# Reordered loads, statistics, fills and first projections at the start of a window-attention kernel

## What was changed

The second half of ScalarE's loads (tables, bias, identity blocks) goes to SyncE's queue, between image 0 and image 1, with a semaphore of its own. On VectorE the statistics of image 1 come behind the weights, and so do ScalarE's bias copies. `yw_hi` and `yw_lo` of units 0 and 1 are written by GpSimd in the first block. The projections of units 0 and 1 rotate over four banks. The memsets of `kblk` move from VectorE to GpSimd, `o_t` and `loc` are zeroed at their borders alone, slot 1 of the fills comes later, and the waits are for the tiles that are needed.

```diff
@@ first block @@
-                     (ident[:], ident_d), (mask[:], mask_d), (negmask[:], negmask_d), (pick[:], pick_d),
-                     (vpool[:], vpool_d), (flip[:], flip_d),
-                     (bias_raw[:], bias_t), (bias_nraw[PIX:P], bias_n),
-                     *((q1[s][PIX:P, i, :], eyes_d) for s in range(2) for i in range(2)),
-                     *((kz_lo[s][g][PIX:P, i, :], eyes_d) for s in range(2) for g in range(2) for i in range(2)),
+                     (ident[:], ident_d),
                      (vec(BSTAT, PIX, P), b_static.rearrange("(p a) -> p a", a=1))]
...
+            later = [(mask[:], mask_d), (negmask[:], negmask_d), (pick[:], pick_d), (vpool[:], vpool_d), (flip[:], flip_d),
+                     (bias_raw[:], bias_t), (bias_nraw[PIX:P], bias_n),
+                     *((q1[s][PIX:P, i, :], eyes_d) for s in range(2) for i in range(2)),
+                     *((kz_lo[s][g][PIX:P, i, :], eyes_d) for s in range(2) for g in range(2) for i in range(2))]
...
-                for b in range(3):
-                    load_x(b)
+                load_x(0)
+                for dst, src in later:
+                    sp.dma_start(dst, src).then_inc(s_wb, 16)
+                load_x(1)
+                load_x(2)
                 sp.wait_ge(s_ylo, 2)
                 load_x(3)
+                sp.wait_ge(s_wb, 16 * len(later))
@@ GpSimd @@
+                pool.wait_ge(s_ylo, 1)
+                for s in range(2):
+                    for src, dst in ((slab_hi, yw_hi), (slab_lo, yw_lo)):
+                        pool.tensor_copy(dst[s][:].rearrange("p w (r c) -> p w r c", r=WS),
+                                         windows(src[0], s)).then_inc(s_zero, 1)
@@ ScalarE: these lines move from ahead of the weights to behind them @@
+                act.wait_ge(s_wb, 16 * len(later))
                 act.wait_ge(s_zero, ZEROED)
                 for slot in range(2):
                     for hh in range(2):
                         act.activation(shift[slot][hh][0:PIX, :], bias_raw[0:PIX, hh, :], ACT.Copy).then_inc(s_bias, 1)
                 act.activation(bias_q[PIX:P], bias_nraw[PIX:P], ACT.Copy).then_inc(s_bias, 1)
@@ VectorE @@
                 channel_moments(0)
                 coefficients(0)
-                channel_moments(1)
...
                     dve.tensor_copy(eye2[half], ident[half, half])
+                channel_moments(1)
+                dve.wait_ge(s_bias, 5)
+                for hh in range(2):
+                    dve.tensor_tensor(bias_lo[PIX:P, hh, :], bias_raw[0:PIX, hh, :], shift[0][hh][0:PIX, :], ALU.subtract)
                 channel_moments(2)
@@ second block @@
+            def projection_bank(n, g):
+                return (ps_p, ps_2[0], ps_2[1], ps_o[0])[(6 * n + g) % 4] if n < 2 else ps_p
...
@@ SyncE @@
                 load(2)
-                sp.wait_ge(s_blank, BLANKS)
+                sp.wait_ge(s_blanked, 1)
                 block_keys(0, 0)
-                sp.wait_ge(s_blanked, BLANKED)
                 copy_hi_queries(0, 0)
+                sp.wait_ge(s_blanked, 5)
                 copy_keys(0, 0)
                 copy_queries(0, 0)
-                sp.wait_ge(s_blank, 2 * BLANKS)
+                sp.wait_ge(s_blanked, BLANKED)
                 block_keys(1, 1)
@@ TensorE @@
-                    bank_ = ps_p
-                    if g == 0:
-                        pe.wait_ge(s_yw, 2 * n + 2)
+                    bank_ = projection_bank(n, g)
+                    if g == 0 and n >= 2:
+                        pe.wait_ge(s_yw, 2 * n - 2)
...
-                    if n < UNITS and past(6 * n + g):
-                        pe.wait_ge(s_lo, 6 * n + g)
+                    back = 6 * n + g - (3 if n < 2 else 0)
+                    if n < UNITS and past(back):
+                        pe.wait_ge(s_lo, back)
...
+                pe.wait_ge(s_blank, 2)
                 for w in range(UW):
                     max_scores(0, 0, w)
                 pe.wait_ge(s_max, UW)
                 turn_maxima()
+                pe.wait_ge(s_blank, 2 * BLANKS)
@@ GpSimd @@
-                for part in (*o_t, *loc):
-                    pool.memset(part[:].rearrange("p r f g -> p (r f g)"), 0.0).then_inc(s_blanked, 1)
                 for slot in range(2):
+                    pool.memset(kblk[slot][0:PIX], 0.0).then_inc(s_blanked, 1)
                     for g in range(2):
                         pool.memset(kz_hi[slot][g][:], 0.0).then_inc(s_blanked, 1)
                         pool.memset(kz_lo[slot][g][0:PIX], 0.0).then_inc(s_blanked, 1)
-                for n in range(3):
-                    if n == 2:
-                        pool.wait_ge(s_proj, 7 * n - 8)
-                    for part in range(2):
-                        window_order(n, n, part)
+                    if slot == 0:
+                        for part in (*o_t, *loc):
+                            pool.memset(ap(part, WS * WQ, 0, P, 0, [[WG, WS * PH], [WG - 1, 2]]), 0.0).then_inc(s_blanked, 1)
+                        pool.wait_ge(s_proj, 6)
+                        for part in range(2):
+                            window_order(2, 2, part)
@@ VectorE: fill(slot) without its memset, in two parts @@
+                fill_keys(0)
+                for g in range(GL):
+                    lo_parts(0, 0, g)
+                block_queries(0, 0, range(FOUR))
+                fill_queries(0)
+                for g in range(GL):
+                    lo_parts(1, 1, g)
                 for w in range(UW):
                     maxima(0, w)
                 max_operand(0, 0)
+                fill_keys(1)
+                fill_queries(1)
```

More of the change, by code:

```diff
@@ L133, in build, with windows @@
         slab_lo = [tile(mid, f"slab_lo{i}", [P, WS + 2, WP], F16) for i in range(2)]
+        yw_hi = [tile(mid, f"yw_hi{i}", [P, UW, PIX], F16) for i in range(2)]
+        yw_lo = [tile(mid, f"yw_lo{i}", [P, UW, PIX], F16) for i in range(2)]
         gn = tile(mid, "gn", [P, B, 9], F32)
+        def windows(part, s):
+            c0 = 1 + UC * (s % 2)
+            return part[:, 1:1 + WS, c0:c0 + UC].rearrange("p r (w c) -> p w r c", w=UW)
         def slab_rows(k):
@@ L169, in build @@
             s_w = sem("weights_loaded")
+            s_wb = sem("tables_loaded")
             s_x = [sem(f"x_half_loaded{i}") for i in range(2 * B)]
@@ L266, in _ @@
                 pool.wait_ge(s_zero, ZEROED + 8)
+                pool.wait_ge(s_ylo, 1)
[3 more added lines that the diff above has]
+                                         windows(src[0], s)).then_inc(s_zero, 1)
+                pool.wait_ge(s_zero, ZEROED + 12)
             @block.scalar
@@ L288, in _ @@
                 act.wait_ge(s_w, LOADED)
[L289 to L293, removed]
                 for n in range(TAPS):
@@ L318, in _ @@
                 last.then_inc(s_shi, 1)
+                act.wait_ge(s_wb, 16 * len(later))
+                act.wait_ge(s_zero, ZEROED)
+                for slot in range(2):
+                    for hh in range(2):
+                        act.activation(shift[slot][hh][0:PIX, :], bias_raw[0:PIX, hh, :], ACT.Copy).then_inc(s_bias, 1)
+                act.activation(bias_q[PIX:P], bias_nraw[PIX:P], ACT.Copy).then_inc(s_bias, 1)
                 for b in range(1, B):
@@ L329, in _ @@
                 moments(0)
-                moments(1)
                 pe.wait_ge(s_w, LOADED)
@@ L346, in _ @@
                 pe.matmul(ps_b[:, 1:2], wf_t[PIX:P, :], vec(BSTAT, PIX, P), start=True, stop=True).then_inc(s_stat, 1)
-                for b in range(2, B):
+                for b in range(1, B):
                     moments(b)
@@ L399, in _ @@
                 dve.tensor_scalar(dyn[:, 3, :], dyn[:, 1, :], vec(WK), vec(BK), ALU.mult, ALU.add)
-                dve.wait_ge(s_bias, 5)
-                for hh in range(2):
-                    dve.tensor_tensor(bias_lo[PIX:P, hh, :], bias_raw[0:PIX, hh, :], shift[0][hh][0:PIX, :], ALU.subtract)
                 for n in range(TAPS):
@@ L453, in build @@
             x_rows = tile(ctx, "x_rows", [P, WS + 2, W], F32)
-            yw_hi = [tile(ctx, f"yw_hi{i}", [P, UW, PIX], F16) for i in range(2)]
-            yw_lo = [tile(ctx, f"yw_lo{i}", [P, UW, PIX], F16) for i in range(2)]
             q_st = [tile(ctx, f"q_st{s}", [P, 2, UN], F16) for s in range(2)]
@@ L481, in build @@
             s_blanked = sem("group_and_output_tiles_zeroed")
-            BLANKS, BLANKED = 1 + 2 + 4, 8 + 4
+            BLANKS, BLANKED = 2 + 4, 2 + 8 + 4
             s_yw = sem("window_order_written")
@@ L519, in rows @@
                 return shifted
-            def windows(part, s):
-                c0 = 1 + UC * (s % 2)
-                return part[:, 1:1 + WS, c0:c0 + UC].rearrange("p r (w c) -> p w r c", w=UW)
+            def projection_bank(n, g):
+                return (ps_p, ps_2[0], ps_2[1], ps_o[0])[(6 * n + g) % 4] if n < 2 else ps_p
             def value_cols(bank_, hh):
@@ L580, in copy_keys @@
                         return
```

(12 more changed lines are left out.)

## The program it belongs to

```python
def _gn(v, G=32, eps=1e-05): ...             # (g - mean) / sqrt(var + eps) per image and group of 4 channels
x = x + _L0_conv_ref(_gn(x), ...)            # x: (4, 128, 96, 96) f32
x = x + _L1_conv_ref(_gn(x), ...)

# _L0_conv_ref: 16 heads of 8 channels, windows of 8 x 8 pixels
local = _bn(_conv(x, w_local2, 0), bn2_s, bn2_b) + _bn(_conv(x, w_local1, 1), bn1_s, bn1_b)
q, k, v = windows_of(_conv(x, w_qkv, 0))
dots = jnp.einsum('wnid,wnjd->wnij', q, k) * scale
attn = jax.nn.softmax(dots + bias[None], axis=-1)
out = jnp.einsum('wnij,wnjd->wnid', attn, v)
out = ax + ay + local                        # ax, ay: average pools of out along rows and columns
out = _conv(out, w_dw, (ws - 1) // 2, groups=C)      # 8 x 8 depthwise
out = _conv(_bn(out, bnp_s, bnp_b), w_pw, 0)
# _L1_conv_ref: dynamic 3x3 on 64 channels, static 3x3 on the others, then a 1x1 fuse
```

## Baseline

| what | us |
|---|---|
| median of 3 runs (2722.91 to 2726.55) | 2723.2 |
| the profiled execution's own time | 2723.43 |
| its span in the profile | 2721.6 |
| TensorE busy (share of the span) | 2418.3 (89%) |
| VectorE busy | 2142.0 (79%) |
| statistics of image 1 on VectorE, 51.52 to 63.21 | 11.7 |
| bias lo part (L402) on VectorE | 1.28 |
| slot 1: memset of `kblk` (L1087) on VectorE | 2.62 |
| slot 1: copies into `kblk` and `qblk2` (L1089, L1091), 141.22 to 144.93 | 3.7 |
| granted TensorE clock, mean of the span | 0.966 |

### Profiler output for the unedited kernel

One profiled execution on the slowest core, in us unless ns is written; L12 is line 12 of the kernel. 1 busy time (PEld: TensorE's weight loads), 2 busy tenths in 40 slices (PEclk: granted clock), 3 DMA queues, 4 the chain that ended last, 5 costly groups with the idle time before them and its releaser, 6 DMA issues. The chain is left out here.

```text
span 2721.6 us, 77448 instructions
## 1 busy us (share of the span) xinstructions
PE 2418.3 (89%) x31302; PEld 1465.3 (54%) x31302; DVE 2142.0 (79%) x3864; ACT 1599.1 (59%) x3015; POOL 918.4 (34%) x906
## 2 busy tenths in 40 slices
PE   0289999999999999999999999958898893899899
PEld 0145555555555555555555555535555551566576
DVE  4768888888888888888888888858888866678683
ACT  1147777677777677777777777634444543455453
POOL 1224444444444444444444444442222212000000
PEclk9989999999999999999999999979999996899899
DMA  7134444444444444444444444467777746754742
GB/s 254 73 73 117 117 117 116 115 114 117 112 116 115 115 115 115 115 115 116 114 116 117 117 117 117 109 142 177 199 190 189 196 132 222 204 142 131 214 117 85
DMA packets 277604, 366.88 MB, mean 135 GB/s; under 512 B 178401, under 2 KB 229569, under 8 KB 275713
## 3 DMA queue, kind: packets, MB, share of 16 engines
q1 hardware_dynamic: 272688, 359.43, 50.7%
q10 hardware_dynamic: 4560, 2.50, 0.4%
HBM read 141.22 MB, written 78.64 MB: 81 GB/s over the span
## 5 line engine op out<-in xcount | busy, mean ns | idle before, releaser
L952 POOL TENSOR_TENSOR p_lo<-p,p_hi 128x512 f16<-128x512 f32 x576 | 681.4, 1183 | 886.6 <-ACT p_hi L871 729.4
L870 ACT ACTIVATE p<-ps 128x512 f32<-128x512 f32 x576 | 344.0, 597 | 130.2 <-PE ps L749 125.6
L1027 DVE TENSOR_REDUCE mx<-ps 128x8 f32<-128x512 f32 x576 | 388.5, 689 | 17.2 <-PE ps L718 8.4
L871 ACT ACTIVATE p_hi<-ps 128x512 f16<-128x512 f32 x576 | 340.6, 591 | 0.0
L1584 PE MATMUL ps_y<-z,wd_hi 128*64 128x384 f16 x864 | 286.1, 332 | 11.6 <-DMA z<-zs_lo 11.6
L655 PE MATMUL ps_l<-slab_hi,wl_hi 128*128 128x384 f16 x864 | 287.8, 333 | 0.0
L657 PE MATMUL ps_l<-slab_hi,wl_lo 128*128 128x384 f16 x864 | 287.0, 332 | 0.0
L656 PE MATMUL ps_l<-slab_lo,wl_hi 128*128 128x384 f16 x864 | 286.8, 332 | 0.0
L1584 PE MATMUL ps_y<-z,ws_hi 128*64 128x384 f16 x864 | 286.3, 332 | 0.0
L1584 PE MATMUL ps_y<-z,wd_lo 128*64 128x384 f16 x864 | 285.9, 331 | 0.0
L1584 PE MATMUL ps_y<-z,ws_lo 128*64 128x384 f16 x864 | 285.7, 331 | 0.0
(11 more groups left out here) (197 smaller groups left out, 6258.3 us busy)
## 6 DMA issues: line engine op xcount, KB each, us to landing
qblk<-qblk SPq DMA_DIRECT2D x192, 384.0 KB, 5.3
local_d<-loc SPq DMA_DIRECT2D x48, 416.0 KB, 4.9
attn_d<-o_t SPq DMA_DIRECT2D x48, 416.0 KB, 5.7
o_in<-attn_d SPq DMA_DIRECT2D x128, 156.0 KB, 4.3
l_in<-local_d SPq DMA_DIRECT2D x128, 156.0 KB, 3.9
x_rows<-in_x SPq DMA_DIRECT2D x39, 480.0 KB, 6.2
xb<-in_x SPq DMA_DIRECT2D x8, 2304.0 KB, 17.5
kz_hi<-k_hi SPq DMA_DIRECT2D x192, 96.0 KB, 2.5
```

The costliest lines, as they stand in the source:

```text
L870: act.activation(p32[w % SLOTS][:], ps_2[w % 2][:], ACT.Exp)
L871: act.activation(p_hi[w % SLOTS][:], ps_2[w % 2][:], ACT.Exp).then_inc(s_exp, 1)
L952: pool.tensor_tensor(p_lo[w % SLOTS][:], p32[w % SLOTS][:], p_hi[w % SLOTS][:], ALU.subtract).then_inc(s_plo, 1)
L1027: dve.tensor_reduce(mx[:, w * HALF:(w + 1) * HALF], ps_1[w % 2][:].rearrange("p (h j) -> p h j", h=HALF), AX.X, ALU.max).then_inc(s_max, 1)
```

## Forecast, written ahead of the run

TensorE was taken to bound the kernel from the first scores on. From 2723 us, 22 for the second block and 3 or 4 for the first were subtracted, giving 2697 us, between 2679 and 2707.

## Measured

Run time went down by 0.72%.

| | before | after |
|---|---|---|
| median, us (lowest to highest, 4 runs each) | 2724.41 (2722.91 to 2726.55) | 2705.09 (2704.41 to 2705.58) |
| ratio to before (95% interval) | | 0.9928 (0.9911 to 0.9946) |
| span of the profiled execution, us | 2721.6 | 2703.8 |
| second block starts (GpSimd's first fill) | 110.65 | 111.50 |
| first scores (`ps<-shift,pick`) | 167.74 | 152.42 |

A forecast was written before the change was run, and what follows sets the result against it.

The forecast's parts named there:

- The gain lies in how much earlier the steady work starts: Whole kernel: TensorE-bound and untouched from first scores on, so the gain is an earlier start than 167.74 us.
- The window copies made early give 11 us: Second block's start: TensorE idles until 122.67 for GpSimd's window copies; moved into the first block, about 11 us go.
- Four banks bring unit 0's projection to 6 us and unit 1's to 5: Second block's first projections: 12.2 and 13.4 us in one bank become 6 and 5 over four; 14 to 15 us go.
- the way to a slower kernel: Weights only near 60 us, and GpSimd fills contending with VectorE deliver unit 1's blocked keys 20 us late: 2730; slower 0.03.
- The block's terms sum to 22 us: Second block: window copies and four banks, less slot 1's fills and late blocked keys, give about 22 us.
- Slot 1's fills behind the row maxima cost 4 us: Second block: slot 1's fill copies, now between the row maxima and the first unit, cost 4 us.
- late blocked keys: Second block, unit 1: GpSimd's longer fills may hold its blocked keys for 1 us.
- The first block gives 2 to 4 us, the weights being complete near 50: First block: scaling starts 15 us earlier than 65.17; image 1's 11.6 us of statistics and 1.3 of bias leave 2 to 4.
- The bias part: First block: bias work now after the weights, with image 1's statistics, taking 1.3 us off the gain.
- The stated chance of up to 20 us: First block: if the small vectors slip past before image 1, the gain is up to 20 us.

## Looking back

### Why the prediction came out at the edge of its range

The forecast was 2697 us (2679 to 2707), the measurement 2705.09. **The main cause of the gain is the four banks**: with the rest of the change in place and one bank for the first projections, the kernel took 2722.71 us, the same as before (ratio 1.000). They carry it together with the window copies that are made early. From the start of the second block to first scores is 16.2 us shorter (57.1 to 40.9): 12.0 by TensorE's earlier start, 9.0 in the two projections, less 4.8 in the rest. Whether the banks would bring the gain without the early copies was not run. **The main cause of its small size is twofold**: the weights land as late as 53.7 us (with images 1 to 3 held back until the small loads had landed, the kernel took 2680.44 us), and VectorE's f16 operations stand still while GpSimd fills (with GpSimd's second fills held back, 2697.35 us).

- *The gain lies in how much earlier the steady work starts.* Right within 1.8 us: from first scores to the last weighted values the attention loop took 1633.4 us before and 1635.2 after. With the second block's part and the early window copies alone the kernel took 2705.53 us; with only the first block's reordering, 2723.03.
- *The window copies made early give 11 us.* Right on TensorE's first matmul (12 us after the second block began, then at once). But with one bank this brought no gain: TensorE next waited 7.0 us for VectorE, and first scores came at 169.5 us, against 167.7 before.
- *Four banks bring unit 0's projection to 6 us and unit 1's to 5.* This is the step that failed, in size: they measured 9.2 and 7.5. The estimate took TensorE's own time and left out VectorE, which was held by GpSimd's memsets (copies of 7.48 us, multiplications of 8.63 us). When GpSimd's second fills wait for VectorE, unit 1's projection takes 2.7 us. For unit 0 this is read from the trace; no run took its contention away. The two projections were 5.7 us longer than forecast, the largest miss in this block. The prediction named this contention only as the way to a slower kernel, though the trace of the kernel before showed it: a copy of 3.80 us beside memsets that took 0.96 later.
- *The block's terms sum to 22 us.* They do not: 11 and 14 to 15, less 4 and 1, are 20 to 21. Measured were 16.2.
- *Slot 1's fills behind the row maxima cost 4 us.* Nearly right: TensorE waited 5.12 us, and putting them ahead of the maxima took that wait away (2701.54 us in all). The 1 us set down for late blocked keys was not seen.
- *The first block gives 2 to 4 us, the weights being complete near 50.* The order of events was right, but nothing was left. The weights were complete at 53.7, so scaling started 11.4 us earlier and not 15. From there the block took 57.8 us and not 45.5: 11.7 of these 12.3 us are the statistics. The bias part, set down at 1.3 us more, had stood behind the scaling before too and added 0.6 at most. The block ended 0.9 us later, which is less than profiles of this order differ among themselves (111.1 to 112.6). The stated chance of up to 20 us was not idle: when the loads of images 1 to 3 waited for the weights, the scaling started at 29.9.
- *Not in the prediction:* unit 0 of the loop ran partly at the lower clock. From first scores to first weighted values took 7.7 us (152.4 to 160.1) where it had taken 5.9 (167.7 to 173.6). So the loop ended 13.5 us earlier, not 15.3.
- *Still open, and in part luck:* the stretch from the last weighted values to the end, with no changed line, was 4.3 us shorter in the profile after (916.2 us against 920.5). In the profiles of the six experiments it was 914.2 to 918.3. Without these 4.3 us the time would have been near 2709, outside the range. The pooling and depthwise block showed a granted clock of 0.93 before and 0.96 after; but with one bank it showed 0.94, and the stretch took 916.1 us. Whether any of it follows from the change is not shown.

### What to carry to other kernels

When small loads and large ones share the DMA engines, a small one issued behind others can land as late as the large ones end: here at 53.7 us, with the images done near 57. If work waits for the small ones, start the large ones after them: one wait was worth 24.7 us here, more than the whole change (19.3). A fill moved from VectorE to an idle GpSimd is not free when VectorE has f16 copies to do meanwhile; count who stands still. And when an engine's first wait goes, look for the next one down the same chain before counting the gain.

### What the runs showed of the hardware

**Small loads land late beside large ones in the other queue.** `wqkv_raw` (384 rows of 512 B, 24 for each of 16 DMA engines) landed 25.6 us after its issue beside image 0 and image 1, and 15.5 to 15.7 us where tables followed image 0. A last load of 4.5 KB took 35.2 us beside images 1 to 3 (issued at 18.51, landed at 53.7, when image 3 was under way too), and 7.7 without them. The Trainium skill (DMA: Bandwidth & Descriptors, Queues, rings and completion order) says that each DMA engine goes round robin between the queues that have work, a packet at a time. These landings agree, but the views show when a load lands and not the order of its packets.

**VectorE's f16 operations from SBUF to SBUF and GpSimd's memsets hold each other up.** A `kblk` copy took 5.99 us beside a 5.21 us memset, and 0.95 alone; `qblk` 7.65 us beside a series of five memsets, and 0.41 alone. Operations of VectorE that read PSUM (`k_lo`, 0.55 us) took the same in both. It goes both ways: with VectorE's copies running, two GpSimd memsets took 1.55 us each that take 0.73 alone. The single-line view of `kblk`, after:

```profile
L1111 DVE COPY kblk<-bias_q x4: 953/1262/5986, 111.5 to 148.4; 64x3072 f16<-64x3072 f16 x4
```

The Trainium skill (SBUF — State Buffer, Who interferes with whom) states that VectorE in a two-port mode and GpSimd take one pair of ports by an exclusive lock, and the later one stands until the other's instruction is done. The copy agrees. The multiplication stood through five instructions and not one: it started 0.5 us after the first memset and ended only 0.2 us after the last (130.18).

**The lower clock after the row maxima.** In the stretches below (busy time and instructions of PE, of its weight loads, of DVE, ACT and POOL, then granted clock, DMA share, GB/s) TensorE of the changed kernel is granted 1.2 GHz (0.50) after the transpose of the maxima, while it idles and on into the next projection and first scores:

```profile
145.70:150.70 5.00, 0.29 (x1) 0.10 (x1) 4.58 (x8) 0.00 (x0) 0.00 (x0) 0.54 0.00 0
150.70:152.70 2.00, 1.36 (x5) 0.47 (x7) 0.59 (x2) 0.18 (x1) 0.00 (x0) 0.50 0.00 0
152.70:154.70 2.00, 2.00 (x14) 0.98 (x11) 0.87 (x2) 1.97 (x3) 0.00 (x0) 0.50 0.00 0
```

With that idle time taken away the clock was as low. The same place with slot 1's fills ahead of the maxima, and then in the kernel before:

```profile
146.70:148.70 2.00, 1.36 (x6) 0.50 (x8) 1.45 (x3) 0.48 (x1) 0.00 (x0) 0.59 0.00 0
```

```profile
167.90:169.90 2.00, 2.00 (x20) 1.01 (x18) 1.43 (x4) 1.87 (x3) 0.00 (x0) 1.00 0.00 0
```

Nor does it need the changed second block. With only the first block's reordering, and the second block's lines as before, TensorE was granted 0.59 and 0.56 there (167.7 to 171.7), its first scores ran at 0.64 us a matmul and not 0.41, and first weighted values came 6.8 us after them and not 5.9. Of the eight kernels profiled the one before alone was granted 1.00 there; what sets it apart is open.
